# Layer 0 of a two-layer state-space kernel: three of eight chunks of the B product on VectorE instead of two

**Profile.** One profiled execution on the slowest core, in us unless ns is written; L12 is line 12 of the kernel. 1 busy time (PEld: TensorE's weight loads), 2 busy tenths in 40 slices (PEclk: granted clock), 3 DMA queues, 4 the chain that ended last, 5 costly groups with the idle time before them and its releaser, 6 DMA issues. The chain is left out here.

```text
span 1991.3 us, 25623 instructions
## 1 busy us (share of the span) xinstructions
PE 1828.7 (92%) x9810; PEld 1071.0 (54%) x9810; DVE 1501.6 (75%) x1421; ACT 1074.5 (54%) x1445; POOL 854.8 (43%) x406
## 2 busy tenths in 40 slices
PE   5898898997984899999999999999749999999999
PEld 3676676666674455555555555555434444444444
DVE  5788989989985799999999999999765445432333
ACT  6787787888873555555555555555333322221222
POOL 2688688687692355555445545545300000000000
PEclk8999999999996899999999999999869999999999
DMA  5115216216116511431162115222120121021111
GB/s 196 38 47 189 75 38 224 75 38 230 28 53 236 210 59 59 158 134 59 59 232 102 59 59 213 83 65 74 69 94 12 64 85 63 22 84 64 63 63 42
DMA packets 93789, 189.96 MB, mean 95 GB/s; under 512 B 11122, under 2 KB 27762, under 8 KB 89586
## 3 DMA queue, kind: packets, MB, share of 16 engines
q1 hardware_dynamic: 93682, 188.52, 27.5%
HBM read 156.52 MB, written 31.98 MB: 95 GB/s over the span
## 5 line engine op out<-in xcount | busy, mean ns | idle before, releaser
L909 PE MATMUL ps<-pool 128*128 128x512 f16 x3840 | 854.8, 380 | 23.0 <-DVE pool L1790 19.0
L909 PEld LDWEIGHTS ps<-pool 128*128 128x128 f16 x3840 | 376.5, 98 | 450.1 <-issue 24.4
L2075 POOL TENSOR_TENSOR sc<-sc,bc 128x1024 f32<-128x1024 f32 x128 | 301.9, 2358 | 383.8 <-DVE pool L1803 261.1
L1569 DVE TENSOR_TENSOR_SCAN sc<-sc,ps 128x1024 f32<-128x1024 f32 x128 | 291.6, 2281 | 59.2 <-PE ps L737 42.7
L1961 POOL TENSOR_TENSOR sc<-sc,bc 128x1024 f32<-128x1024 f32 x128 | 306.6, 2408 | 45.2 <-DVE sc L1569 27.9
L1785 DVE TENSOR_TENSOR_SCAN sc<-sc,ps 128x1024 f32<-128x1024 f32 x128 | 292.1, 2282 | 4.3
L1355 ACT ACTIVATE sc<-pt,negA 128x511 f32<-128x511 f32 x256 | 163.8, 710 | 163.5 <-DVE sc L1785 150.6
L711 PEld LDWEIGHTS ps<-bc,x_sb 128*128 128x128 f32 x1536 | 193.8, 204 | 47.9 <-issue 20.1
L711 PE MATMUL ps<-bc,x_sb 128*128 128x128 f32 x1536 | 203.8, 289 | 16.7 <-DVE sc L1569 12.2
L1778 DVE TENSOR_TENSOR ps<-pt,bc 128x1024 f32<-128x1024 f32 x128 | 185.2, 1447 | 5.2 <-DMA x_sb<-z 1.9
L1450 ACT ACTIVATE bc<-ps 128x512 f32<-128x512 f32 x64 | 38.2, 597 | 275.4 <-PE ps L909 275.3
(11 more groups left out here) (160 smaller groups left out, 2088.3 us busy)
## 6 DMA issues: line engine op xcount, KB each, us to landing
pool<-in_w SPq DMA_DIRECT2D x33, 1024.0 KB, 5.5
bc<-bc SPq DMA_DIRECT2D x32, 1024.0 KB, 9.2
bc<-bc SPq DMA_DIRECT2D x40, 512.0 KB, 6.4
pool<-in_W1T SPq DMA_DIRECT2D x9, 1024.0 KB, 7.4
bc<-in_W3T SPq DMA_DIRECT2D x9, 1024.0 KB, 9.6
pt<-prep SPq DMA_DIRECT2D x16, 512.0 KB, 6.2
pool<-w2h SPq DMA_DIRECT2D x16, 512.0 KB, 4.9
pool<-in_inw SPq DMA_DIRECT2D x8, 512.0 KB, 4.6
```

The source lines that it names most:

```text
L909: ins = mm(out, wt[a], tok[b], start=(first and m == 0), stop=(last_k and m == 2))
L1569: V.tensor_tensor_scan(flat(h0[:, m % NH]), flat(dA0[:, m % ND]), ps[:, o:o + 2 * L], 0.0, ALU.mult, ALU.add).then_inc(scan_done, 1)
L2075: ins = G.tensor_tensor(h, h, bc[:, 1, NS * c:NS * c + NS, :], ALU.mult)
```

**Timings so far.**

| what | value |
|---|---|
| median of 3 runs | 1994.09 us (1992.37 to 1994.21) |
| the profiled execution | 1993.08 us, span 1991.3 us |
| TensorE busy over the span | 1828.7 us (92%) |
| VectorE busy | 1501.6 us (75%) |
| ScalarE busy | 1074.5 us (54%) |
| GpSimd busy | 854.8 us (43%) |
| first to last start of layer 0's scan (L1569) | 42.5 to 605.2 us |

**Reference program.**

```python
# layer 0, 4 sequences of 512 tokens, 512 channels (4 tiles of 128), 16 states
x  = in_proj(ctx);  u = silu(causal_conv4(x) + conv_b)
dt_lo, Bm, Cm = split(x_proj(u));  delta = softplus(dt_proj(dt_lo) + b)
dA = exp(delta * A)                              # A = -exp(A_log)
state = state * dA + (delta * u) * Bm            # scan over the 512 tokens
y = sum_over_states(state * Cm) + D * u
x = x + tanh(g) * y * silu(layernorm(x).T)       # then the feed-forward block
```

**Patch.** VectorE makes the product with B in chunks 1, 3 and 6 of each eight (it was 2 and 5), TensorE in the other five (it was six). GpSimd builds five diagonal B matrices per sequence instead of six, and three B chunks are broadcast by DMA instead of two. The small pieces of all five lists are moved to other steps. The square root of layer 0's second normalisation takes a scale of 1/S_X² and a bias of EPS/S_X², and the multiplication by S_X on VectorE behind it goes away.

```diff
+    epsx = sb("epsx", [P, 1])
...
-    BY_V = (2, 5)
+    BY_V = (1, 3, 6)
     BY_PE = tuple(c for c in range(NCH) if c not in BY_V)
...
# SyncE: issues of the B broadcasts of the next sequence
-                load_b(b + 1, 2)
                 load_c(b + 1, 0)
...
                 load_c(b + 1, 1)
+                load_c(b + 1, 2)
+                load_b(b + 1, 1)
             next_had(8 * b + 5)
...
-                load_b(b + 1, 5)
+                load_b(b + 1, 3)
...
                 load_c(b + 1, 6)
+                load_b(b + 1, 6)
                 load_c(b + 1, 7)
...
# TensorE, before(b, s): a part of the new places
+            if s == 2:
+                hadamard(8 * b + 0)
+            if s == 3:
+                in_proj(j1, 0)
             if s == 4:
                 in_proj(j1, 1)
-                in_proj(j1, 2)
+            if s == 5:
                 d_times_u(ET * b + 1)
+                turn_z(b, 0)
...
+            if s == 8:
+                turn_q(b, 2)
+                turn_z(b, 2)
+            if s == 10:
+                turn_q(b, 3)
...
# ScalarE
-        def std_of(stats, n, dst, src, done):
+        def std_of(stats, n, dst, src, done, scaled=False):
...
-            A(dst, src[:, :, 1], ACT.Sqrt, bias=epsc[:, 0:1]).then_inc(done, 1)
+            A(dst, src[:, :, 1], ACT.Sqrt, bias=(epsx if scaled else epsc)[:, 0:1], scale=1 / S_X ** 2 if scaled else 1.0).then_inc(done, 1)
...
# VectorE
+        V.memset(epsx[:, :], EPS / S_X ** 2)
...
             own.link(V.reciprocal(rstd[:, :], rstd[:, :]))
-            own.link(V.tensor_scalar(rstd[:, :], rstd[:, :], S_X, None, ALU.mult))
             V.scalar_tensor_tensor(out=shift, in0=mv[:, :, 0], scalar=-1.0, in1=rstd[:, :], op0=ALU.mult, op1=ALU.mult).then_inc(inv1, 1)
...
# VectorE, before(b, s): a part of the new places
-            if s == 4:
-                taps(j1, 0)
+            if s == 0:
+                if b:
+                    moments_z(b)
             if s == 5:
+                chain_b(2 * b, 1)
                 taps(j1, 1)
             if s == 11:
-                gate(ET * b)
-            if s == 12:
-                if b:
-                    moments_x(b - 1)
+                if b:
+                    moments_x(b - 1)
...
# GpSimd, before(b, s)
-            if s == 5:
-                if b:
-                    add_x(ET * b - 1)
-            if s == 11:
+            if s == 3:
+                make_q0(ET * b + 1)
+            if s == 9:
+                add_x(ET * b + 0)
+            if s == 13:
                 make_q0(ET * b + 2)
-            if s == 15:
-                delta1_a(2 * b + 1, 0)
-            if s == 26:
-                if more:
-                    diag(b + 1, 1)
-            if s == 28:
-                if more:
-                    diag(b + 1, 3)
+            if s == 21:
+                make_q0(ET * b + 3)
+            if s == 27:
+                if more:
+                    make_q0(ET * b + 4)
...
# GpSimd, ahead of the loop and in it
-        diag(0, 0)
-        diag(0, 1)
+        diag(0, BY_PE[0])
+        diag(0, BY_PE[1])
...
-            if b == 0 and s + 2 in BY_PE:
-                diag(0, s + 2)
+            if b == 0 and s + 2 < len(BY_PE):
+                diag(0, BY_PE[s + 2])
```

More of the change, by code:

```diff
@@ L423, in _ @@
             more = b + 1 < NB
-            next_had(8 * b)
             if more:
                 load_inw(j0)
+            next_had(8 * b)
+            next_had(8 * b + 1)
             load_dtw(j1)
[L428 to L431, removed]
             if more:
                 load_ctx(b + 1)
-            store_d1(b, 0)
-            next_had(8 * b + 3)
             store_bc1(b)
@@ L438, in _ @@
                 load_xpw(j0)
+            next_had(8 * b + 2)
+            store_d1(b, 0)
+            if more:
                 load_dtw(j0)
+            next_had(8 * b + 3)
+            store_u1(b)
             next_had(8 * b + 4)
             if more:
+                load_xpw(j0 + 1)
+            store_d1(b, 1)
+            if 1 <= b <= 2:
+                store_x(b - 1)
+            if more:
                 store_c(b + 1)
-                load_b(b + 1, 2)
                 load_c(b + 1, 0)
-            store_d1(b, 1)
-            if more:
-                load_xpw(j0 + 1)
                 load_c(b + 1, 1)
+                load_c(b + 1, 2)
+                load_b(b + 1, 1)
             next_had(8 * b + 5)
-            if more:
-                load_c(b + 1, 2)
             if 1 <= b <= 2:
@@ L454, in _ @@
             if more:
-                load_b(b + 1, 5)
+                load_b(b + 1, 3)
             next_had(8 * b + 6)
+            if more:
+                load_inw(j0 + 1)
             if b:
                 store_xT(b - 1)
-            store_u1(b)
             if more:
                 load_c(b + 1, 3)
+            next_had(8 * b + 7)
+            if more:
                 load_c(b + 1, 4)
-                load_inw(j0 + 1)
                 load_c(b + 1, 5)
                 load_c(b + 1, 6)
+                load_b(b + 1, 6)
                 load_c(b + 1, 7)
-            next_had(8 * b + 7)
         def unit_load(b, et):
@@ L748, in before @@
                 dt_proj(2 * b, 3)
+            if s == 2:
+                hadamard(8 * b + 0)
+            if s == 3:
+                in_proj(j1, 0)
             if s == 4:
                 in_proj(j1, 1)
-                in_proj(j1, 2)
+            if s == 5:
                 d_times_u(ET * b + 1)
+                turn_z(b, 0)
             if s == 6:
                 hadamard(8 * b + 1)
-            if s == 9:
-                turn_q(b, 3)
-            if s == 10:
-                turn_z(b, 3)
@@ L759, in before @@
-            if s == 11:
-                d_times_u(ET * b + 2)
-            if s == 12:
-                x_proj(j1, 1)
-            if s == 13:
-                dt_proj(j1, 1)
+            if s == 7:
+                turn_z(b, 1)
+            if s == 8:
+                turn_q(b, 2)
+                turn_z(b, 2)
+            if s == 10:
+                turn_q(b, 3)
             if s == 17:
+                hadamard(8 * b + 3)
+            if s == 18:
                 if more:
                     in_proj(j0, 2)
-            if s == 18:
+            if s == 19:
@@ L769, in before @@
                 if more:
                     in_proj(j0, 3)
-            if s == 22:
-                if b:
[L773 to L781, removed]
-            if s == 26:
-                if b:
[L784 to L787, removed]
@@ L789, in beside @@
-        def beside(b, s):
-            j1, j0 = 2 * b + 1, 2 * b + 2
-            more = b + 1 < NB
[L793 to L796, removed]
-            if s == 4:
-                in_proj(j1, 3)
-            if s == 5:
[L800 to L813, removed]
-            if s == 15:
[L815 to L818, removed]
@@ L819, in beside @@
                 if b:
                     turn_x(b - 1, 0)
-            if s == 20:
+            if s == 21:
                 d_times_u(ET * b + 3)
[L823 to L829, removed]
+            if s == 26:
                 if more:
                     dt_proj(j0, 1)
-            if s == 26:
                 hadamard(8 * b + 5)
@@ L836, in beside @@
                     logits(b - 1, 1)
+            if s == 28:
                 if more:
                     d_times_u(ET * b + 4)
-            if s == 28:
+            if s == 29:
+                if b:
+                    logits(b - 1, 2)
+                    turn_x(b - 1, 3)
+            if s == 30:
+                hadamard(8 * b + 6)
+        def beside(b, s):
+            j1, j0 = 2 * b + 1, 2 * b + 2
+            more = b + 1 < NB
+            if s == 4:
+                in_proj(j1, 2)
+                in_proj(j1, 3)
+            if s == 9:
+                turn_z(b, 3)
+            if s == 10:
+                x_proj(j1, 0)
+                x_proj(j1, 1)
+                hadamard(8 * b + 2)
+            if s == 12:
+                d_times_u(ET * b + 2)
+                dt_proj(j1, 0)
+            if s == 13:
+                dt_proj(j1, 1)
+            if s == 14:
+                if more:
+                    in_proj(j0, 0)
+            if s == 16:
+                if more:
+                    in_proj(j0, 1)
+            if s == 20:
+                dt_proj(j1, 2)
+            if s == 21:
+                dt_proj(j1, 3)
+                if b:
+                    logits(b - 1, 0)
+            if s == 22:
+                if more:
+                    x_proj(j0, 0)
+            if s == 23:
+                if more:
+                    x_proj(j0, 1)
+            if s == 24:
+                hadamard(8 * b + 4)
+                if more:
+                    turn_b(b + 1)
+            if s == 25:
+                if b:
+                    turn_x(b - 1, 1)
+                if more:
+                    dt_proj(j0, 0)
+            if s == 27:
                 if b:
                     turn_x(b - 1, 2)
```

(219 more changed lines are left out.)

**Predicted.** TensorE and VectorE, 88% busy each, were taken to share the 565 us pipeline's limit, VectorE alone afterwards. 23.6 us more VectorE work less 34 us of waits gave -10 us: 1984 us, range 1970 to 2000 us.

**Outcome.** Change in run time: +0.87%.

| | before | after |
|---|---|---|
| median of 4 runs each | 1993.36 us | 2010.48 us (2008.66 to 2012.92) |
| ratio | | 1.0087, 95% interval 1.0069 to 1.0104 |
| span of the profiled execution | 1991.3 us | 2007.7 us |
| layer 0 pipeline, first scan's start to last scan's end | 565.1 us | 587.1 us |
| last scan of layer 0 to first scan of layer 1 (the tail) | 49.8 us | 45.3 us |

The pipeline grew by 22.0 us, the tail gave 4.5 us back and the rest 2.3 us.

The account below looks back on a forecast made before the run.

Parts of the forecast that it names:

- the work put on VectorE: Layer 0's pipeline: 16 products of 1.66 us, 26.6 us, less 3.0 us for the dropped multiplication; VectorE rises to about 520 us.
- the work taken off TensorE: Layer 0's pipeline: 16 products of eight matmuls go, 128 x 0.288 = 36.9 us; TensorE falls to about 463 us.
- two thirds of VectorE's waits for TensorE: Layer 0's pipeline: 34 us of the 51.2 us that VectorE idles waiting for TensorE were to go.
- the first sequence: Layer 0's pipeline: most of the gain should come here, where VectorE idles 26 us of 141 us.
- The way to the other side: Layer 0's pipeline: waits come from pieces' places in TensorE's list; 50 us or more idle stays, 5 to 10 us slower; slower 0.21.
- The tail, which should not move: Behind layer 0's pipeline: the tail, like the later layers, was forecast not to move.

**Why the prediction was wrong.**

**The main cause of the outcome.** VectorE sets most of the pace of layer 0's pipeline, and the change gave it 24 us more to do while its idle time stayed. Its busy time in the pipeline went from 497.1 to 521.0 us (+23.9), its idle time from 68.1 to 66.1 us (-2.0), the pipeline from 565.1 to 587.1 us (+22.0). With VectorE's product of chunk 3 cut to an eighth of its tokens in the changed kernel, VectorE's busy time fell by 11.0 us, the pipeline by 10.2 us, and the kernel came within 0.27% of before; VectorE still had 12.9 us more to do than before, and the pipeline was 11.8 us longer. In the kernel before, 19.9 us less work on VectorE took 12.4 us off the pipeline. The third B chunk that is broadcast by DMA isn't what VectorE waited for: the waits that end with TensorE or ScalarE make up 65.9 of its 66.1 us of idle time.

**Right in size, in part by luck: the work put on VectorE.** The prediction put 16 x 1.66 = 26.6 us on VectorE less 3.0 us for the multiplication that goes, +23.6 us; measured +23.9 us. The products alone grew by 24.6 us. The rest came out near the forecast by parts that it didn't have: the small instruction behind the multiplication fell from 2.28 to 0.99 us, another rose from 0.78 to 1.67 us (three of each), and a softplus piece rose by 5.5 us in all. The price of 1.66 us was no constant either: the same product took between 1.21 and 3.43 us by what GpSimd was doing, 1.62 us on average after the change, but 1.99 us with the new chunks and the old places.

**Mis-sized: the work taken off TensorE.** The prediction had 128 x 0.288 = 36.9 us and TensorE's busy time falling from 499.7 to about 463 us. The 0.288 us is the length of one record; a product of eight matmuls has 16 records, which overlap. By the busy time of all of them a product costs 200.7 / 95 = 2.1 us (the row's 1522 records are 95 products), and 16 products 34 us. The sum was near that by luck. Measured, the products' busy time fell from 200.7 to 181.4 us, and all of TensorE's only to 492.7 us; the third part below says why.

**Wrong: that two thirds of VectorE's waits for TensorE (34 of 51 us) would go, since TensorE had 37 us less to do.** This step decides the sign. They hardly went: waits of the scan that end with a sum on TensorE were 42.7 us before and 40.1 us after, those that end with its product 8.5 and 5.4 us, and VectorE's idle time fell by 2.0 us in all where 34 us were forecast. In the kernel before, with seven of eight matmuls of one more chunk left out on TensorE and nothing put on VectorE, they were 41.3 us and the time was 0.9991 of before (0.9977 to 1.0006). Less load on TensorE at one chunk was worth nothing that could be measured. (That chunk, 3, had only 4.7 us of VectorE's idle time; relief at chunk 1, where 18.1 us stood, wasn't tried on TensorE alone.) The prediction read "idle until TensorE's sum" as "TensorE has too much to do". What it is, the traces show in three parts.

*First, the waits sit at a series of instructions.* The scan of a step waits for a sum that stands behind a product and any small piece in TensorE's list. Before the change, at steps 22 and 23 of the third sequence (start us, length us, idle time ahead; L711 is the product, L683 a router piece, L737 the sum):

```profile
429.80 1.84 PE L711 MATMUL ps<-bc,x_sb 128*128 128x128 f32 x15
...
429.98 2.29 DVE L1569 TENSOR_TENSOR_SCAN sc<-sc,ps 128x1024 f32<-128x1024 f32 x1 [1.16 <-PE ps L737]
...
431.47 0.96 PE L683 MATMUL ps<-gwT,pool 128*128 128x8 f32 x8
...
432.29 1.07 PE L737 MATMUL ps<-ident,sc 128*128 128x128 f32 x8
...
433.49 2.29 DVE L1569 TENSOR_TENSOR_SCAN sc<-sc,ps 128x1024 f32<-128x1024 f32 x1 [0.86 <-PE ps L737]
```

Product, router piece and sum run one behind the other from 429.80 to 433.36 us, while VectorE has a scan of 2.29 us and little else: it waits 0.86 us ahead of the scan of step 23. A chunk taken off TensorE elsewhere shortens no such series. Nor could TensorE use its slack to run ahead: a product takes over the PSUM banks of the scan two steps back, and TensorE's idle time ahead of its products rose from 16.7 us (12.2 us of it until a scan) to 33.1 us (32.9 us until a scan).

*Second, the change takes three chunks off TensorE and puts two back.* Idle time of VectorE by the chunk of the step, summed over the 16 channel tiles, worked out from VectorE's records between the end of one scan and the end of the next:

| chunk | 0 | 1 | 2 | 3 | 4 | 5 | 6 | 7 |
|---|---|---|---|---|---|---|---|---|
| before (VectorE makes 2, 5) | 12.9 | 18.1 | 3.1 | 4.7 | 8.4 | 1.3 | 5.9 | 13.5 |
| chunk 3 relieved on TensorE, else as before | 13.5 | 16.8 | 2.9 | 0.9 | 10.0 | 1.3 | 4.0 | 14.3 |
| new chunks (1, 3, 6), old places | 13.9 | 6.6 | 9.8 | 1.7 | 4.9 | 14.8 | 1.9 | 10.7 |
| after (1, 3, 6, new places) | 11.7 | 5.4 | 6.1 | 6.6 | 5.5 | 2.6 | 3.7 | 24.3 |

With chunk 3 relieved on TensorE alone, its own idle time went from 4.7 to 0.9 us, and chunks 1 and 7 kept theirs. With the small pieces left in place, chunks 1, 3 and 6 lost 18.5 us of waits, and chunks 2 and 5, back on TensorE, gained 20.2 us. In the changed kernel the places keep chunks 2 and 5 low, but 10.8 us come up at chunk 7.

*Third, the granted clock took back most of TensorE's relief.* The time in the pipeline in which the granted clock was 0.5 (1.2 GHz, half speed) went from 58 to 109 us. TensorE's work counted at full speed (busy time less half of what was busy at half speed) fell from 473 to 444 us, 29 us, its busy time by 7 us. The largest of the chunk 7 waits after the change, at the same step 23 of the third sequence (L715 is the product, L741 the sum), falls into such a stretch:

```profile
442.70 1.88 PE L687 MATMUL ps<-gwT,pool 128*128 128x8 f32 x8 [1.40 <-ACT pt L1098]
...
443.32 2.29 DVE L1575 TENSOR_TENSOR_SCAN sc<-sc,ps 128x1024 f32<-128x1024 f32 x1
...
444.43 3.76 PE L715 MATMUL ps<-bc,x_sb 128*128 128x128 f32 x16
...
447.99 1.69 PE L741 MATMUL ps<-ident,sc 128*128 128x128 f32 x8
...
449.81 2.29 DVE L1575 TENSOR_TENSOR_SCAN sc<-sc,ps 128x1024 f32<-128x1024 f32 x1 [4.21 <-PE ps L741]
```

```profile
444.00:450.00 6.00, 6.00 (x28) 5.60 (x29) 1.79 (x2) 5.94 (x7) 5.23 (x4) 0.56 0.66 235
```

The second fence is the busy time by engine from 444 to 450 us, with the granted clock of 0.56 behind GpSimd's column. The product took 3.76 us and the sum 1.69 us, where the rows of before have 1.84 us (15 of 16 records) and 1.07 us; VectorE waited 4.21 us. The mean granted clock over the whole kernel was 0.954 to 0.960 in 26 executions of before, 0.946 to 0.948 in the four of the changed kernel, and 0.952 to 0.953 in the four of the changed kernel with 160 matmuls added on TensorE, whose half-speed time in the pipeline was 82 us. TensorE was busy for 88%, 84% and 86% of the pipeline in these three. The Trainium skill ("TensorE: Matmul & The Clock Gate", "Part 1: The HAM clock gate") says that the gate goes by how busy the engine has been of late; by that rule an idler TensorE gets slower, and these three clocks agree. Chunk 3's relief on TensorE alone in the kernel before isn't clear: half speed was 75 us in its profiled execution, but its ten executions had 0.953 to 0.958, which overlaps with before.

Half speed has a share in the waits. Of VectorE's idle time in the pipeline, 5.9 us fell into half-speed stretches before and 14.8 us after; outside them it went from 62 to 51 us. So some 11 us of waits did go, and 9 us came back at half speed. At chunk 7, eight waits of 1.4 us or more make 19.7 of the 24.3 us, and ahead of the scan behind each of them TensorE had run at half speed for 1.5 to 4.6 of the last 5 us. Without the 14.8 us the pipeline would be 572 us, still 7 us over before, which has its own 5.9 us in; this is an estimate, and it leaves out waits that half speed causes later. Within the kernel before, executions at a lower clock were longer too (1988.7 us at 0.959 and 0.960, 2001.3 us at 0.955). The clock alone doesn't order the kernels: the one with the 160 matmuls added had a higher clock than the changed kernel and was 17 us slower. How much of the 17 us lost by the change is half speed's stays open.

**Partly right: the first sequence.** The prediction looked for most of the gain where VectorE idled 26 us of 141 us. It cut the pipeline of before at 183, 325 and 466 us, while the last scans of the sequences end at 180.4, 326.9 and 474.3 us; by the scans the first sequence had 24.6 us of idle time. It fell to 15.8 us, but busy time rose from 113.2 to 125.1 us, and the sequence took 140.9 instead of 137.8 us. In the second, idle time rose from 14.6 to 19.7 us and the sequence grew by 8.0 us; the third and fourth grew by 6.5 and 4.5 us.

**The way to the other side was named, but given too little weight.** The prediction said that waits from the order of pieces might stay at 50 us or more and the kernel end near 2001 us. The idle time stayed at 66 us, and the kernel ended 9.5 us above that. The mechanism was there, but it was given a chance of one in five, because the waits for TensorE were read as its load.

**The tail, which should not move, gave 4.5 us back.** (What is behind it gave 2.3 us.) The 32 router matmuls behind the last sequence, before, then after:

```profile
621.46 6.83 PE L899 MATMUL ps<-gwT,pool 128*128 128x8 f32 x32
```

```profile
644.17 4.00 PE L903 MATMUL ps<-gwT,pool 128*128 128x8 f32 x32
```

In the clock's records of before, half speed holds from 613 to 654 us, over the whole piece; after the change it holds from 637 to 644 us and again from 647 us, and most of the piece lies between. That is 2.8 us of the 4.5 us, and the other 1.7 us stay open; the tail was as long as before again (49.8 us) in both kernels with only chunks or only places changed.

**What to carry to other kernels.**

Two engines at 88% each are not two equal limits: cut some of a stage's work on each engine alone and time it. Here 19.9 us less work on VectorE took 14.6 us off the time (0.73%), and seven of eight matmuls of a chunk less on TensorE nothing that could be measured. By that rate 23.9 us more on VectorE would be 23.9 x 14.6 / 19.9 = 17.5 us slower, and the change measured 17.1 us; that the two are so close is luck, as in the pipeline alone the rate is 12.4 / 19.9, which makes 14.9 us, and the pipeline grew by 22.0 us. The rate gives the sign, not the size. Before counting on a wait to go, look which instructions stand in series ahead of it, and count the work that a new split brings back as well as what it takes away. Where VectorE and GpSimd both read two large operands, price an instruction by where it falls beside the other engine's, not by its mean.

**What the runs showed of the hardware.**

VectorE's product of two SBUF operands into PSUM took 1.21 us alone and up to 3.43 us when a GpSimd instruction was running: the rest of that instruction plus 1.09 us, in all 32 products of before and all 48 of the changed kernel. GpSimd's next instruction waited in turn, 1.24 us behind a product of 3.36 us. The scan, with one operand in PSUM, kept its 2.28 us throughout. The Trainium skill ("SBUF — State Buffer", "SBUF: two separate sides") describes this as an exclusive lock on a shared pair of ports, held for a whole instruction; the trace agrees for this product, by the lengths just given. Four kernels with chunks or pieces at other steps therefore had products of 1.62, 1.66, 1.99 and 2.00 us on average without any change to the instruction, a spread of 18 us over 48 of them, as large as the whole loss. A TensorE with less to do ran at half speed for longer in the changed kernel: 109 us instead of 58 us of the pipeline, and its busy time fell by 7 us where its work at full speed fell by 29 us. With 160 matmuls added, half speed fell to 82 us.
